# A transformer layer with routed experts on one core: the expert stage moved one batch step earlier, and the sums of the expert outputs moved to VectorE

## The chip, the core and the metric

The kernel runs on one core of a Trainium2 chip. The metric is the device time of one execution in microseconds; for each kernel several executions are timed and the median is given. One more execution is recorded by the hardware profiler; its own time and the span of its instructions are given beside the median.

## What is computed

The input has 8 batches of 1024 tokens of 128 numbers. For each token, with `xn` the layer-normed input:

```python
x  = L0_attn_src
xn = layernorm(x)
out = x + attn_block(xn) + experts(xn)
# attn_block(s): x = s + linear_attention(layernorm(s)); return x + gelu(layernorm(x) @ w1 + b1) @ w2 + b2
# experts(s): the 2 best of 8 gates per token; each chosen expert: swiglu(dense_1) then dense_2;
#             the two outputs are added with softmax weights
```

The attention is linear (features elu + 1, 16 heads of 8), so that one 128x128 product of keys and values per batch is all that a batch's tokens share. Everything is float32; the larger products are made of three products of float32r parts (a "high" part and the rest).

## The kernel before, in words

All of it is one program with an order written out by hand for each of the five engines, which meet at semaphores. It has four stages.

In the first stage all 8 batches are loaded and normed, transposed into `aT_all`, and gated. From the gates VectorE works out the two best experts of each token and a slot for each (token, expert) pair in a list in HBM, `expert_rows`.

The second stage is a pipeline of batch steps. `pe_step(b, ff, att, proj)` (L1251) and its twins `act_step` (L552) and `dve_step` (L1004) hold, for a step b, three pieces of three batches, interleaved: the feed-forward block of batch b (`ff`), the attention of batch b + 1 (`att`) and the projection of queries, keys and values of batch b + 2 (`proj`). A whole step has all three. `MID = NBATCH - 2` (L57) says how many whole steps stand in front of the experts: the loops over `range(-1, MID)` run steps -1 to 5 (L598, L1054, L1325). Beside these steps GpSimd scatters the 8192 rows into `expert_rows` (`scatter_rows`, L404 to L408): 64 instructions for the first choice and 64 for the second, each of 128 rows, one after the other.

The third stage is the experts: 71 tiles of 256 rows, each of one expert. SyncE loads the weights (`load_weights`, L252) and rows (`load_rows`, L264) by register values. The first weights of `w2_ring` wait for all splits of the tokens (`aT_split`), since the ring lies in the memory of `aT_all`; the first rows wait until all scatters have landed (L265 to L269). For each tile TensorE transposes the rows (`rows_up`, L1328), ScalarE (`high_x`, L601) and VectorE (`low_x`, L1057) part them, TensorE makes the two products up (`expert_up`, L1337; L1347 and L1357) and one down (`expert_down`, L1363; L1371), and GpSimd scatters the output rows to `expert_out` (L434), at index `token` for the first choice and `token + 8192` for the second.

The fourth stage is what is left of the batch steps (L639, L1085, L1390): step 6 (feed-forward of batch 6 with attention of batch 7, no projection) and step 7 (feed-forward of batch 7). Beside it the expert outputs are loaded in token order (`load_y`, L310), first choices over `aT_all`, second choices over `xn_rows`, and added to `x_all`. For batches 2 to 5 (`PAIRS`, L208) GpSimd adds the two outputs (`sum_y`, L439) and VectorE adds the sum; for the other four VectorE makes both adds (`add_y`, L990). Finished batches are stored by SyncE (`store`, L319).

The order on VectorE in a step, which the change touches, is `mask_kv` and `divide` of batch b + 1 (its attention), then what stands in `more`, then the residual of the first half of the feed-forward (`add_ff(b, 0)`), `split_a` of batch b + 2, then `after_attention`, `second_norm` (a Newton iteration of small operations, with `add_ff(b, 1)` inside) of batch b + 1, the features of batch b + 2, and `add_x1`. In step 7 the adds of batches 2 to 7 come first:

```python
if b == NBATCH - 1:
    for y in range(2, b):
        add_y(y, (s("res_done"), 2 * y + 2))
    add_y(b, (s("x1_added"), b + 1))
    dve.wait_ge(s("sum_done"), NBATCH)
```

On TensorE the order in a step is: two products up of the feed-forward (`ff_up`, L1232), `kv_acc` (L1177), two more up, `attend` (L1186, which waits for `mask_kv`), `ff_down` of the first half (L1247), `trans_y` (L1193), four up, `out_proj` (L1201), `ff_down` of the second half (which waits for `add_ff(b, 0)`), the projections of batch b + 2, and `trans_b` (L1212, which waits for `bb`, the end of `second_norm`).

Buffers of the steps serve the experts too: rows go to `xg_first`, `ek` and `x1`, output rows to `bb`, so that a step behind the experts must not write these before the last output rows have been scattered (`back_dma`).

Of the kernel before, what the change touches and what calls it, by code (L numbers as in the profile page):

```python
# [12 lines left out]
ALU = mybir.AluOpType  # L13
# [18 lines left out]
def layer_kernel(nc, x, wqkv, wo, w1, w2, wgate, vecs, ew1, ew2g, erow, out):  # L32
    NBATCH, SEQ, D = x.shape
# [22 lines left out]
    DT = 5  # L56
    MID = NBATCH - 2  # L57
    NB = 4
# [10 lines left out]
    with ExitStack() as ctx:  # L69
# [137 lines left out]

        PAIRS = range(2, 6)  # L208
        UP_BANKS = ((5, 7, 6, 7), (6, 7, 6, 7))
# [9 lines left out]
        def _(sp):  # L219
# [32 lines left out]
            def load_weights(n, e):  # L252
                u = n % RW
                free_wait(sp, s("w1_low"), n - RW + 1)
                sp.dma_start(ew_ring[:, u, :], ew1[bass.ds(e, 1)].rearrange("a p f -> (a p) f")).then_inc(ew_in[u], 16)
                free_wait(sp, s("d2_done"), n - RW + 1)
                if n == 0:
                    sp.wait_ge(s("aT_split"), NG)
                sp.dma_start(w2_ring[:, u, :], ew2g[bass.ds(e, 1)].rearrange("a p f -> (a p) f"))\
                    .then_inc(ring_in[u], 16)  # L260
                sp.dma_start(br_ring[0:3, u, :], brow[:, bass.ds(e, 1), :].rearrange("k a f -> k (a f)"))\
                    .then_inc(ring_in[u], 16)

            def load_rows(n, j):  # L264
                u = n % RX  # L265
                if n == 0:
                    sp.wait_ge(s("pad_dma"), 16 * (NE + 1))
                    for q in range(4):
                        sp.wait_ge(list_dma[q], list_count(q, LISTS))  # L269
                if n == RX // 3:  # L270
                    sp.wait_ge(s("kf_ready"), NG)
                if n == 2 * RX // 3:
                    sp.wait_ge(s("x1_added"), MID + 1)
                if n >= RX:
                    for t in range(2):
                        m = n - RX
                        sp.wait_ge(back_dma[m % 2 * 2 + t], 16 * (m // 2 + 1))
                sp.dma_start(xg[u].rearrange("p t w -> p (t w)"),
                             xs_v[bass.ds(j, 1)].rearrange("a p w -> (a p) w")).then_inc(rows_in[u], 16)
# [34 lines left out]
            sp.wait_ge(s("x1_ready"), 2 * MID + 2)  # L314
            for b in range(NBATCH - 1):
                for k in range(2):
                    load_y(k, b)

            def store(b):  # L319
                sp.wait_ge(s("sum_done"), b + 1)  # L320
                sp.dma_start(out_v[:, b], x_all[:, b * TPB:(b + 1) * TPB, :]).then_inc(s("out_dma"), 16)
            for b in range(2):
                store(b)
            sp.wait_ge(s("x1_ready"), NG)
            for k in range(2):
                load_y(k, NBATCH - 1)
            for b in range(2, NBATCH - 1):
                store(b)
# [7 lines left out]
        def _(pool):  # L336
# [101 lines left out]

            def sum_y(b):  # L439
                for k in range(2):  # L440
                    pool.wait_ge(y_in[k][b], 16)
                y0 = yc[0][:, b * TPB:(b + 1) * TPB, :]
                g.tensor_tensor(y0, y0, yc[1][:, b * TPB:(b + 1) * TPB, :], ALU.add).then_inc(s("pair_done"), 1)
            for b in PAIRS:
                sum_y(b)

        @block.scalar
        def _(act):
# [74 lines left out]
            def elu_k(b, h):  # L523
                gi = 2 * b + h
                act.wait_ge(s("kv_done"), gi + 1)
                free_wait(act, s("kf_ready"), gi - 1)
                kv = banks[:, 2 * h:2 * h + 2, :].rearrange("p a (c n) -> p (a c) n", n=2 * D)
                a.activation(ek[:, h], kv[:, :, 0:D], ACT.Relu, scale=-1.0).then_inc(s("ke1"), 1)
                free_wait(act, s("kvacc_done"), b)
                a.activation(vv[:, h, :, 0:D], kv[:, :, D:2 * D], ACT.Copy).then_inc(s("v_ready"), 1)  # L530
                act.wait_ge(s("ke1"), gi + 1)
                a.activation(ek[:, h], ek[:, h], ACT.Exp, scale=-1.0).then_inc(s("ke_ready"), 1)
# [19 lines left out]
            def act_step(b, ff, att, proj, more, split):  # L552
                if ff:
                    gelus(b, 0)
                if proj:
                    for h in range(2):
                        high_a(b + 2, h)
                for y in more:
                    rows_norm(y)
                if att:  # L560
                    for h in range(2):
                        evac_y(b + 1, h)
                if ff:
                    gelus(b, 1)
                if split:
                    for n in range(PRE):
                        high_w(n)
                if proj:
                    a.activation(warm[:, 0:1], cols[:, 0:1], ACT.Exp)
                    elu_q(b + 2, 0)  # L570
                    elu_k(b + 2, 0)
                    elu_q(b + 2, 1)
                if att:
                    evac_b(b + 1, 0)
                if proj:
                    elu_k(b + 2, 1)
                if att:
                    evac_b(b + 1, 1)

            def high_w(n):  # L580
                u = n % RW
                act.wait_ge(ew_in[u], 16 * (n // RW + 1))
                if n == 0:
                    act.wait_ge(s("aT_split"), NG)
                free_wait(act, s("v_done"), n - RS + 1)
                a.activation(w1_split[:, n % RS, 0, :], ew_ring[:, u, :], ACT.Copy).then_inc(s("w1_high"), 1)  # L586
# [39 lines left out]
            for n in range(2):  # L626
                high_x(n)
            for n in range(NM + 1):
                if n < NM:
# [8 lines left out]

            for b in range(MID, NBATCH):  # L639
                act_step(b, True, b + 1 < NBATCH, False, (), False)  # L640

        @block.vector
        def _(dve):
# [89 lines left out]

            def split_rows():
                n3 = 3 * NE
                dve.wait_ge(s("er_in"), 48)
# [4 lines left out]
                v.tensor_tensor(er_rest[0:n3, :], er_raw[0:n3, :], er_part[0:n3, 0, :], ALU.subtract)\  # L741
                    .then_inc(s("er_step"), 1)
                dve.wait_ge(s("er_step"), 3)
                v.tensor_copy(er_part[0:n3, 1, :], er_rest[0:n3, :]).then_inc(s("er_step"), 1)
# [245 lines left out]
            def add_y(b, after):  # L990
                dve.wait_ge(*after)
                xb = x_all[:, b * TPB:(b + 1) * TPB, :]
                if b in PAIRS:
                    dve.wait_ge(s("pair_done"), b - PAIRS[0] + 1)
                    v.tensor_tensor(xb, xb, yc[0][:, b * TPB:(b + 1) * TPB, :], ALU.add).then_inc(s("sum_done"), 1)  # L995
                    return
                halves[0] += 1
# [6 lines left out]
            def dve_step(b, ff, att, proj, more, split):  # L1004
                if att:
                    mask_kv(b + 1)
                if att:
                    for h in range(2):
                        divide(b + 1, h)
                if b == NBATCH - 1:  # L1010
                    for y in range(2, b):
                        add_y(y, (s("res_done"), 2 * y + 2))
                    add_y(b, (s("x1_added"), b + 1))
                    dve.wait_ge(s("sum_done"), NBATCH)
                if more:
# [3 lines left out]
                if b == MID:  # L1019
                    for y in range(2):  # L1020
                        add_y(y, (s("res_done"), 2 * y + 2))
                    for q in range(4):
                        dve.wait_ge(back_dma[q], 16 * ((NM - q // 2 + 1) // 2))
                if proj:
                    for h in range(2):
                        split_a(b + 2, h)
# [16 lines left out]
                if att:  # L1043
                    split_b(b + 1, 1)
                    add_x1(b + 1)

            def low_w(n):
# [4 lines left out]

            rest = {0: second_best, 1: second_slots, 2: table_ends, 3: table_places, 4: split_rows}
            for b in range(-1, MID):  # L1054
# [21 lines left out]
            for n in range(2):  # L1076
                low_x(n)
            for n in range(NM):
                limit(n)
# [5 lines left out]
            for b in range(MID, NBATCH):  # L1085
                dve_step(b, True, b + 1 < NBATCH, False, None, False)

        @block.tensor
        def _(pe):
# [238 lines left out]
            def rows_up(n):  # L1328
                if n == 0:
                    pe.wait_ge(s("kf_ready"), NG - 1)  # L1330
                pe.wait_ge(rows_in[n % RX], 16 * (n // RX + 1))
# [5 lines left out]
            def expert_up(n):  # L1337
# [4 lines left out]
                if n == 0:  # L1342
                    pe.wait_ge(s("kf_ready"), NG)
                free_wait(pe, s("sg_ready"), n - 1)
# [5 lines left out]
                if n == 0:  # L1350
                    pe.wait_ge(s("qf_ready"), NG)
                if n == 1:
# [37 lines left out]
            for b in range(MID, NBATCH):  # L1390
                pe_step(b, True, b + 1 < NBATCH, False)

# [35 lines left out]
```

## Time and profile before

| | |
|---|---|
| median of 3 runs | 523.38 us (522.61 to 524.26) |
| the profiled execution | 524.08 us |
| its span, first to last instruction | 522.3 us |
| mean granted clock of TensorE | 0.967 of 2.4 GHz |
| busy: TensorE / VectorE / ScalarE / GpSimd | 467.0 / 394.1 / 326.9 / 354.9 us |

The span is the time in which instructions ran; what lies around it (524.08 - 522.3) is start and end of the program. Busy time of an engine is a sum over the whole span and says nothing of where it was the one that others waited for; for that the windows, the waits and the timeline are read.

### The profile page before, as it was taken

The numbers are of one execution on the slowest core, as the hardware profiler recorded it, in microseconds if no ns is written. First come the engines' busy times: TensorE is split into PE (matmuls) and PEld (weight loads), VectorE is DVE, ScalarE is ACT, GpSimd is POOL, SyncE is SP. The second block draws the span as 40 slices with busy tenths as digits, with TensorE's granted clock in tenths as the row PEclk, the third lists the DMA queues.
The fourth block names the chain that finished last, engine by engine and source line by source line (L and its number), as shares of the span: only waits on it lengthen the run. The fifth ranks groups of instructions, "written<-read, shape, count | busy, mean of one in ns | idle before, by whom it ended". The sixth has DMA issues, their size and how long they took to land. (4 is left out here: it accounts for less than half of the span.)

```text
span 522.3 us, 11682 instructions
## 1 busy us (share of the span) xinstructions
PE 467.0 (89%) x3569; PEld 429.6 (82%) x3586; DVE 394.1 (75%) x957; ACT 326.9 (63%) x744; POOL 354.9 (68%) x349
## 2 busy tenths in 40 slices
PE   2599488899999999999699999999999999999566
PEld 2488377788888888888599999999999999998555
DVE  5984877986959787766677777777787778764984
ACT  2398646775656566566567766777777677773132
POOL 8599577777787777770068778777777786773510
PEclk9999688999999999999799999999999999999969
DMA  7400011111131111214167686777687776824964
GB/s 248 148 3 1 6 53 52 48 53 53 58 125 53 49 56 52 72 53 135 51 175 225 190 251 194 241 204 240 201 247 204 231 224 193 251 90 149 399 248 173
DMA packets 47192, 74.42 MB, mean 142 GB/s; under 512 B 9197, under 2 KB 29561, under 8 KB 47130
## 3 DMA queue, kind: packets, MB, share of 16 engines
q1 hardware_dynamic: 38490, 56.62, 35.4%
q0 software_dynamic: 8640, 17.06, 9.5%
q8 instruction: 29, 0.48, 0.4%
q14 instruction: 33, 0.27, 0.2%
HBM read 51.17 MB, written 23.39 MB: 143 GB/s over the span
## 5 line engine op out<-in xcount | busy, mean ns | idle before, releaser
L406 POOL DMA_INDIRECT expert_rows<-xn_rows,slot_u x128 | 130.1, 1017 | 44.7 <-issue 42.3
L434 POOL DMA_INDIRECT expert_out<-bb,xg_first x48 | 56.1, 1169 | 46.2 <-ACT bb L621 29.2
L1371 PE MATMUL banks<-w_ring,hs 128*128 128x128 f32 x568 | 82.9, 282 | 0.5 <-DVE hs L1073 0.5
L1050 DVE TENSOR_TENSOR w_split<-ew_ring,w_split 128x512 fp32r<-128x512 f32 x71 | 49.1, 693 | 39.8 <-ACT w_split L586 39.6
L1371 PEld LDWEIGHTS banks<-w_ring,hs 128*128 128x128 f32 x568 | 75.3, 193 | 1.6 <-DVE hs L1073 0.7
L1357 PE MATMUL banks<-xT_p,w_split 128*128 128x256 f32 x426 | 72.5, 299 | 0.0
L1347 PE MATMUL banks<-xT_p,w_split 128*128 128x256 f32 x426 | 69.4, 299 | 2.8 <-DVE xT_p L1060 2.8
L434 POOL DMA_INDIRECT expert_out<-bb,ek x48 | 55.8, 1163 | 16.2 <-issue 10.7
L434 POOL DMA_INDIRECT expert_out<-bb,x x46 | 52.9, 1149 | 14.3 <-issue 11.3
L1357 PEld LDWEIGHTS banks<-xT_p,w_split 128*128 128x128 f32 x426 | 62.4, 196 | 0.0
L610 ACT ACTIVATE ysb<-banks,w_ring 128x256 f32<-128x256 f32 x142 | 60.0, 483 | 3.9 <-PE banks L1347 3.7
L1247 PEld LDWEIGHTS banks<-w_s,hh 128*128 128x128 f32 x512 | 59.7, 192 | 0.7
L1247 PE MATMUL banks<-w_s,hh 128*128 128x128 f32 x512 | 59.7, 275 | 0.4
L1232 PE MATMUL banks<-bT_p,w_p 128*128 128x512 f32 x192 | 54.8, 421 | 5.8 <-ACT hh L549 3.2
L1347 PEld LDWEIGHTS banks<-xT_p,w_split 128*128 128x128 f32 x426 | 56.3, 193 | 3.9 <-issue 3.1
L1073 DVE SCALAR_TENSOR_TENSOR hs<-ysb,vm 128x512 f32<-128x512 f32 x71 | 49.2, 693 | 6.5
L549 ACT ACTIVATE hh<-banks,cols 128x512 f32<-128x512 f32 x64 | 42.9, 687 | 15.9 <-PE banks L1232 15.0
L1066 DVE TENSOR_SCALAR vm<-banks 128x512 f32<-128x512 f32 x71 | 48.4, 682 | 5.1 <-PE banks L1359 5.1
L1232 PEld LDWEIGHTS banks<-bT_p,w_p 128*128 128x128 f32 x192 | 34.0, 194 | 18.4 <-issue 7.7
L586 ACT ACTIVATE w_split<-ew_ring 128x512 fp32r<-128x512 f32 x71 | 44.7, 630 | 6.3 <-DMA ew_ring<-in_ew 6.2
L1359 PE MATMUL banks<-ones_b,br_ring 128*128 128x256 bf16 x142 | 40.6, 286 | 0.0
L1373 PE MATMUL banks<-br_ring,ones_b 128*128 128x128 bf16 x142 | 31.1, 219 | 0.0
(213 smaller groups left out, 924.5 us busy)
## 6 DMA issues: line engine op xcount, KB each, us to landing
ew_ring<-in_ew SPq DMA_DIRECT2D x71, 256.0 KB
w_ring<-in_ew2g SPq DMA_DIRECT2D x71, 129.0 KB
x_all<-in_src SPq DMA_DIRECT2D x8, 512.0 KB, 4.3
aT_all<-expert_out SPq DMA_DIRECT2D x8, 512.0 KB, 9.7
xn_rows<-expert_out SPq DMA_DIRECT2D x8, 512.0 KB, 10.4
out<-x_all SPq DMA_DIRECT2D x7, 512.0 KB, 3.0
xg_first<-expert_rows SPq DMA_DIRECT2D x24, 132.0 KB
ek<-expert_rows SPq DMA_DIRECT2D x24, 132.0 KB
```

Of the source, the lines that this page charges most:

```text
L406: g.indirect_dma_start(xs, bass.IndirectOffsetOnAxis(ap=index, axis=0), src, None)\
L434: g.indirect_dma_start(ye, bass.IndirectOffsetOnAxis(ap=xg[n % RX][:, t, D:D + 1].bitcast(U32), axis=0), yo[:, n % RY, t, :], None, bounds ...
L586: a.activation(w1_split[:, n % RS, 0, :], ew_ring[:, u, :], ACT.Copy).then_inc(s("w1_high"), 1)
L610: last = a.activation(sg[:, n % 2, f * MT:(f + 1) * MT], banks[:, 2 + n % 2, f * MT:(f + 1) * MT], ACT.Gelu_apprx_sigmoid, bias=w2_ring[:, ...
L1050: v.tensor_tensor(w1_split[:, n % RS, 1, :], ew_ring[:, n % RW, :], w1_split[:, n % RS, 0, :], ALU.subtract).then_inc(s("w1_low"), 1)
L1066: v.tensor_scalar(vm[:, n % 2, :], banks[:, 4 + n % 2, :], 1.0 + LIMIT, 1.0 - LIMIT, ALU.min, ALU.max)\
L1073: v.scalar_tensor_tensor(hs[:, n % 2, :], sg[:, n % 2, :], GATED_LIMIT, vm[:, n % 2, :], ALU.min, ALU.mult).then_inc(s("hs_ready"), 1)
L1232: last = mm(banks[:, UP_BANKS[h][f], :], w1_p[:, w_, f * P:(f + 1) * P], bT_p[:, h, x_, :], start=(i == 0), stop=(i == 2))
L1247: last = mm(banks[:, 5, t * D:(t + 1) * D], hh[:, f, t * P:(t + 1) * P], w2_s[:, f, :], start=False, stop=(f == NF - 1 and t == GT - 1))
L1347: last = mm(banks[:, 2 + n % 2, f * MT:(f + 1) * MT], w1_split[:, n % RS, w_, f * P:(f + 1) * P], xT_p[:, n % RT, x_, :], start=(i == 0), ...
L1357: mm(banks[:, 4 + n % 2, f * MT:(f + 1) * MT], w1_split[:, n % RS, w_, FE + f * P:FE + (f + 1) * P], xT_p[:, n % RT, x_, :], start=(i == 0 ...
L1371: mm(banks[:, 6 + n % 2, t * D:(t + 1) * D], hs[:, n % 2, c * MT + t * P:c * MT + (t + 1) * P], w2_ring[:, u, c * D:(c + 1) * D], start=(c ...
```

## The change

One whole step fewer stands in front of the experts: `MID` becomes 5, so that steps -1 to 4 run ahead and steps 5, 6 and 7 behind, step 5 with its projection of batch 7. The waits of the expert stage for splits, features and keys count up to batch 6 (`QN` = 14 of 16 halves). The parts of batch 7's tokens (`high_a`, `split_a`) must be made before the experts' buffers overwrite `aT_all`; they stand between the first two tiles' rows and the expert loop. `split_rows` (the parts of the expert bias rows), which had step 4's place on VectorE, is cut in two and done in steps 2 and 3 behind the tables. `elu_k` of batch 7 waits until the output rows are scattered. GpSimd adds nothing; VectorE makes all 16 adds: batches 0 and 1 at the end of step 5, batches 2 and 3 ahead of `add_ff` in step 6 and batch 4 at its end, batches 5, 6 and 7 in step 7. The loads of the outputs of batches 6 and 7 each wait for their batch's `x1`, and stores go between them.

```diff
-    MID = NBATCH - 2
+    MID = NBATCH - 3
+    QN = 2 * MID + 4
...
-        PAIRS = range(2, 6)
+        ADDS = {MID: ((), (0, 1)), MID + 1: ((2, 3), (4,)), MID + 2: ((5, 6, 7), ())}
...
                 if n == 0:
-                    sp.wait_ge(s("aT_split"), NG)
+                    sp.wait_ge(s("aT_split"), QN)
...
                 if n == RX // 3:
-                    sp.wait_ge(s("kf_ready"), NG)
+                    sp.wait_ge(s("kf_ready"), QN)
...
-            for b in range(NBATCH - 1):
+            for b in range(MID + 1):
                 for k in range(2):
                     load_y(k, b)
...
-            for b in range(2):
-                store(b)
-            sp.wait_ge(s("x1_ready"), NG)
-            for k in range(2):
-                load_y(k, NBATCH - 1)
-            for b in range(2, NBATCH - 1):
+            left = 0
+            for b in range(MID + 1, NBATCH):
+                sp.wait_ge(s("x1_ready"), 2 * b + 2)
+                for k in range(2):
+                    load_y(k, b)
+                for y in ADDS[b - 1][0] if b - 1 > MID else ADDS[MID][1]:
+                    store(y)
+                    left = y + 1
+            for b in range(left, NBATCH - 1):
                 store(b)
...
-            def sum_y(b):
-                for k in range(2):
-                    pool.wait_ge(y_in[k][b], 16)
-                y0 = yc[0][:, b * TPB:(b + 1) * TPB, :]
-                g.tensor_tensor(y0, y0, yc[1][:, b * TPB:(b + 1) * TPB, :], ALU.add).then_inc(s("pair_done"), 1)
-            for b in PAIRS:
-                sum_y(b)
...
             def elu_k(b, h):
                 gi = 2 * b + h
+                if b == MID + 2:
+                    for q in range(4):
+                        act.wait_ge(back_dma[q], 16 * ((NM - q // 2 + 1) // 2))
...
             for n in range(2):
                 high_x(n)
+            for h in range(2):
+                high_a(MID + 2, h)
...
             for b in range(MID, NBATCH):
-                act_step(b, True, b + 1 < NBATCH, False, (), False)
+                act_step(b, True, b + 1 < NBATCH, b + 2 < NBATCH, (), False)
...
-                if b == NBATCH - 1:
-                    for y in range(2, b):
-                        add_y(y, (s("res_done"), 2 * y + 2))
-                    add_y(b, (s("x1_added"), b + 1))
-                    dve.wait_ge(s("sum_done"), NBATCH)
+                if b >= MID:
+                    for y in ADDS[b][0]:
+                        add_y(y, (s("x1_added"), y + 1) if y == b else (s("res_done"), 2 * y + 2))
+                    if b == NBATCH - 1:
+                        dve.wait_ge(s("sum_done"), NBATCH)
...
                 if b == MID:
-                    for y in range(2):
-                        add_y(y, (s("res_done"), 2 * y + 2))
                     for q in range(4):
                         dve.wait_ge(back_dma[q], 16 * ((NM - q // 2 + 1) // 2))
-                if proj:
+                if proj and b != MID:
                     for h in range(2):
                         split_a(b + 2, h)
...
                     add_x1(b + 1)
+                if b >= MID:
+                    for y in ADDS[b][1]:
+                        add_y(y, (s("res_done"), 2 * y + 2))
...
-            rest = {0: second_best, 1: second_slots, 2: table_ends, 3: table_places, 4: split_rows}
+            rest = {0: second_best, 1: second_slots, 2: ends_and_rows, 3: places_and_rows}
...
             for n in range(2):
                 low_x(n)
+            for h in range(2):
+                split_a(MID + 2, h)
...
             for b in range(MID, NBATCH):
-                pe_step(b, True, b + 1 < NBATCH, False)
+                pe_step(b, True, b + 1 < NBATCH, b + 2 < NBATCH)
```

Here `ends_and_rows` is `table_ends` followed by the first three operations of `split_rows`, and `places_and_rows` is `table_places` followed by its last four. The same waits of ScalarE and TensorE for `aT_split`, `kf_ready` and `qf_ready` take `QN` for `NG`, and the loop over the last steps on VectorE takes `b + 2 < NBATCH` for `False` as on the other two.

## Rows read from the trace of the kernel before

**Rows 1.** Windows around the experts: length, busy of each engine, granted clock, DMA share, GB/s
```profile
249.00:254.40 5.40, 0.74 (x5) 0.44 (x5) 5.40 (x9) 4.22 (x9) 0.00 (x0) 0.92 0.18 52
254.40:260.20 5.80, 5.79 (x27) 5.52 (x28) 2.35 (x5) 2.41 (x6) 0.00 (x0) 0.50 0.20 67
...
490.90:500.40 9.50, 0.00 (x0) 0.00 (x0) 8.79 (x21) 0.00 (x0) 5.83 (x3) 0.76 1.01 385
```

**Rows 2.** Timeline of TensorE: start, length, line, operation, tiles, count, idle before
```profile
79.81 1.12 PE L1212 MATMUL banks<-ident,bb 128*128 128x128 f32 x4 [2.94 <-DVE bb L972]
...
194.79 1.80 PE L1232 MATMUL banks<-bT_p,w_p 128*128 128x512 f32 x6 [0.47 <-DVE qf L782]
...
222.17 1.79 PE L1232 MATMUL banks<-bT_p,w_p 128*128 128x512 f32 x6 [0.49 <-DVE qf L782]
...
227.40 2.12 PE L1186 MATMUL banks<-kvz,qf 128*128 128x144 f32 x16
...
254.41 1.62 PE L1347 MATMUL banks<-xT_p,w_split 128*128 128x256 f32 x6 [2.21 <-DVE xT_p L1060]
```

**Rows 3.** The scatter, L406: its own view, then its group on the page
```profile
L406 POOL DMA_INDIRECT expert_rows<-xn_rows,slot_u x128: 954/966/2060, 63.3 to 233.3; - x128
...
DMA to landing us min/median/max: 2.3/2.3/4.4
...
L406 POOL DMA_INDIRECT expert_rows<-xn_rows,slot_u x128 | 130.1, 1017 | 44.7 <-issue 42.3
```

**Rows 4.** Timeline of SyncE's queue: the first load of expert rows
```profile
244.00 1.66 SPq L278 DMA_DIRECT2D xg_first<-expert_rows  x3
```

**Rows 5.** DMA issues: size of one, median us from issue to landing
```profile
expert_rows<-pad_rows SPq DMA_DIRECT2D x9, 132.0 KB, 2.8
```

**Rows 6.** Groups of VectorE's adds, 476 to 523: busy us, mean ns
```profile
L1002 DVE TENSOR_TENSOR x_all<-x_all,xn_rows 128x1024 f32<-128x1024 f32 x4 | 4.9, 1225 | 0.1
L999 DVE TENSOR_TENSOR x_all<-x_all,aT_all 128x1024 f32<-128x1024 f32 x4 | 4.9, 1220 | 0.0
L995 DVE TENSOR_TENSOR x_all<-x_all,aT_all 128x1024 f32<-128x1024 f32 x4 | 4.6, 1220 | 0.0
```

**Rows 7.** Timeline of VectorE in step 5
```profile
224.55 1.22 DVE L985 TENSOR_TENSOR x_all<-x_all,x 128x1024 f32<-128x1024 f32 x1
226.18 0.35 DVE L799 SCALAR_TENSOR_TENSOR kv_part<-bv_rows,banks 128x128 f32<-128x128 f32 x1 [0.41 <-PE banks L1177]
...
238.61 0.69 DVE L926 TENSOR_TENSOR x<-banks,xn_rows 128x512 f32<-128x512 f32 x1 [3.38 <-PE banks L1201]
...
245.63 2.14 DVE L972 TENSOR_SCALAR bb<-x,mv,newt 128x128 f32<-128x128 f32 x8
```

**Rows 8.** Windows around the end of step -1
```profile
78.00:80.00 2.00, 0.20 (x1) 0.20 (x2) 1.90 (x9) 0.22 (x1) 1.42 (x2) 0.85 0.10 34
...
82.00:84.00 2.00, 2.00 (x11) 1.82 (x11) 1.20 (x3) 1.52 (x4) 1.39 (x3) 0.79 0.10 34
```

**Rows 9.** Timeline of VectorE in step 6
```profile
486.21 0.69 DVE L926 TENSOR_TENSOR x<-banks,xn_rows 128x512 f32<-128x512 f32 x1
...
489.72 2.35 DVE L658 SCALAR_TENSOR_TENSOR part<-part 128x8 f32<-128x8 f32 x1
...
493.21 2.35 DVE L964 SCALAR_TENSOR_TENSOR newt<-newt 128x8 f32<-128x8 f32 x1
...
496.40 1.63 DVE L963 TENSOR_TENSOR newt<-newt 128x8 f32<-128x8 f32 x1
...
499.30 2.14 DVE L972 TENSOR_SCALAR bb<-x,mv,newt 128x128 f32<-128x128 f32 x8 [0.27 <-DVE newt L965]
```

**Rows 10.** Timeline of GpSimd in step 6
```profile
489.71 2.35 POOL L443 TENSOR_TENSOR aT_all<-aT_all,xn_rows 128x1024 f32<-128x1024 f32 x1 [0.46 <-DMA xn_rows<-expert_out]
493.20 4.81 POOL L443 TENSOR_TENSOR aT_all<-aT_all,xn_rows 128x1024 f32<-128x1024 f32 x2 [1.15 <-DMA xn_rows<-expert_out]
```

**Rows 11.** Timeline of TensorE: the last ff_down of step 7
```profile
515.21 0.39 PE L1242 MATMUL banks<-bias,ones_b 128*128 128x512 bf16 x1 [1.04 <-DVE x_all L938]
```

More of the change, by code:

```diff
@@ L583, in high_w @@
                 if n == 0:
-                    act.wait_ge(s("aT_split"), NG)
+                    act.wait_ge(s("aT_split"), QN)
                 free_wait(act, s("v_done"), n - RS + 1)
@@ L732, in fold_parts, with split_rows_high @@
                     .then_inc(s("parts_ready"), 1)
-            def split_rows():
-                n3 = 3 * NE
+            n3 = 3 * NE
+            def split_rows_high():
                 dve.wait_ge(s("er_in"), 48)
@@ L742, in split_rows, with split_rows_low @@
                     .then_inc(s("er_step"), 1)
+            def split_rows_low():
                 dve.wait_ge(s("er_step"), 3)
@@ L992, in add_y @@
                 xb = x_all[:, b * TPB:(b + 1) * TPB, :]
[L993 to L996, printed above, removed]
                 halves[0] += 1
@@ L1019, in dve_step @@
                 if b == MID:
-                    for y in range(2):
-                        add_y(y, (s("res_done"), 2 * y + 2))
                     for q in range(4):
                         dve.wait_ge(back_dma[q], 16 * ((NM - q // 2 + 1) // 2))
-                if proj:
+                if proj and b != MID:
                     for h in range(2):
@@ L1051, in low_w, with ends_and_rows, places_and_rows @@
                                 ALU.subtract).then_inc(s("w1_low"), 1)
-            rest = {0: second_best, 1: second_slots, 2: table_ends, 3: table_places, 4: split_rows}
+            def ends_and_rows():
+                table_ends()
+                split_rows_high()
+            def places_and_rows():
+                table_places()
+                split_rows_low()
+            rest = {0: second_best, 1: second_slots, 2: ends_and_rows, 3: places_and_rows}
             for b in range(-1, MID):
@@ L1085, in _ @@
             for b in range(MID, NBATCH):
-                dve_step(b, True, b + 1 < NBATCH, False, None, False)
+                dve_step(b, True, b + 1 < NBATCH, b + 2 < NBATCH, None, False)
         @block.tensor
@@ L1329, in rows_up @@
                 if n == 0:
-                    pe.wait_ge(s("kf_ready"), NG - 1)
+                    pe.wait_ge(s("kf_ready"), QN - 1)
                 pe.wait_ge(rows_in[n % RX], 16 * (n // RX + 1))
@@ L1342, in expert_up @@
                 if n == 0:
-                    pe.wait_ge(s("kf_ready"), NG)
+                    pe.wait_ge(s("kf_ready"), QN)
                 free_wait(pe, s("sg_ready"), n - 1)
@@ L1350, in expert_up @@
                 if n == 0:
-                    pe.wait_ge(s("qf_ready"), NG)
+                    pe.wait_ge(s("qf_ready"), QN)
                 if n == 1:
```

## The prediction

> **What bounds the kernel now.** I read the profile page for the outline: TensorE is the busiest engine in every stage, so a change pays where TensorE stands still, or where it moves work onto or off the path that TensorE waits on. Then the windows, to find where TensorE stands still around the experts. There are two places [rows 1]: between the last whole step and the first expert (249.0 to 254.4, 0.74 us busy of 5.4) and in the last step but one (490.9 to 500.4, nothing busy in 9.5 us), each followed by a stretch at the lower clock, 1.2 GHz (0.50 in the expert stretch from 254.4 to 260.2). Then the timeline of TensorE: a whole step starts with the first feed-forward product of L1232, at 194.79 and again at 222.17, so a whole step costs 27.38 us, and the first expert product starts at 254.41 [rows 2]. Between them TensorE hardly stands still: the wait ahead of such a step is under half a microsecond.
>
> The third view is GpSimd's scatter of the expert rows: 128 instructions back to back, the last starting at 233.3, each landing about 2.3 us after its issue [rows 3]. The load of the first expert rows waits for all 128 (L264 to L269). SyncE issues it at 244.00 in the kernel before, and not because of the scatter: it came to it late, behind the expert weights, which wait for the last split of step 5 [rows 4]. So the experts start some 8 us after the scatter would let them, and step 5 is what holds them.
>
> **The change, part by part.** The terms are in us, against the profiled span of 522.3 us; the profiled execution took 524.08, and the median of the runs shown is 523.38, 0.70 less. I add the sum of the terms to that median.
>
> *Step 5 goes behind the experts.* Step 4 then ends where step 5 now begins, at 222.17 [rows 2]. The weights wait for 14 splits instead of 16, so they are issued a step earlier, and SyncE stands at the rows long before the scatter is through. The scatter isn't touched. Its last landing is 233.3 + 2.3 = 235.6; a load of 132 KB of pad rows takes 2.8 from issue to landing [rows 5], so rows are in SBUF at about 238.5. Behind that come two transposes, ScalarE's copy and VectorE's rest, about 1.6 together by estimate from their neighbours, and the first expert product starts at 240.1 instead of 254.41: **-14.3**. It would be 239.5 if the scatter's landing and the load run together a little better, 241.5 if the 2.3 counts from the end of the instruction: -14.9 to -12.9. The rest of the 27.4 us that were moved becomes idle TensorE time ahead of the experts. The two high parts and two low parts of batch 7 (high_a, split_a) now stand between the rows of tile 1 and the first swish; they run beside expert product 0, which is at the lower clock: 0.
>
> *The same step, behind the experts,* is the same TensorE program with the same waits: **+27.4** (it could be 27 if the wait for the first gelu overlaps, 28 if the output rows of the last expert delay it).
>
> *split_rows is cut in two* and goes from step 4 to steps 2 and 3, with its three bias DMAs on SyncE, which then stand a step earlier in that queue, ahead of weights that wait anyway. Its VectorE operations there come ahead of add_ff. Even if they delayed TensorE, steps 2 to 4 now have over 13 us of slack before the scatter is through: 0. That cover would be gone only if the scatter were not the last thing.
>
> *Adds of batches 0 and 1 at the end of step 5.* Four adds of 128x1024 cost 4.9 (two pairs of 1.22 and 1.225, [rows 6]). They stand behind add_x1 and ahead of mask_kv of batch 7. In the steps before the experts, add_x1 starts at 224.55, mask_kv starts at 226.18 after 0.41 of idle, and TensorE's attend product, which needs it, starts at 227.40 [rows 2, 7]. mask_kv is three small operations, some 0.7 in all by estimate from the 0.35 of the first, so it is done 0.5 ahead of attend. So of that 4.9 about 0.4 is free and 0.5 more is slack, and attend is late by **+3.9** (3.4 to 4.5). Queued on TensorE behind attend are ff_down and all the rest of the step, and nothing can pass it. The expert outputs for these adds are in SBUF by then: they come a whole step later after the experts than now, where the adds of batches 0 and 1 find their data (L999 has 0.0 of idle ahead of it, [rows 6]).
>
> *The clock after that wait.* TensorE is idle there for some 3.8 us. The nearest row is the idle time of 2.94 before 79.81 [rows 2], after which TensorE ran at 1.2 GHz up to about 82.8 (a mean of 0.79 over 82 to 84 is 0.84 us at 0.50, [rows 8]), 3.0 us that do 1.5 us of work: **+1.5**. None at all if the clock falls too late to meet the work: 0; as long as after the 5.8 us from 254.4 [rows 1]: +2.9.
>
> *Adds of batches 2 and 3* stand in step 6 behind divide and ahead of add_ff. TensorE needs add_ff only for the second ff_down, and VectorE is needed for after_attention; by the distances in a whole step VectorE is done some 1.6 us before that: 0. If that cover is gone, each 1 us more costs 1.
>
> *No sums on GpSimd.* In the last step but one, VectorE's small operations on 128x8, which take 0.17 each, take 2.35, 2.35 and 1.63 in three places, at 489.72, 493.21 and 496.40 [rows 9]. GpSimd's adds run 489.71 to 492.06 and 493.20 to 498.01 [rows 10]: the first two stalls begin within 0.01 of a GpSimd add, the third ends with one. From the first add of after_attention to the start of bb it takes 486.21 to 499.30, 13.09; in a step before the experts the same stretch takes 238.61 to 245.63, 7.02 [rows 7, 9]. TensorE stands still until the first half of bb, at 500.4 [rows 1], so this is on the path: **-6.1** (-4.5 if the final step then waits for something else, -6.5 if idle between them goes too). Late next is the chain of adds in the last step.
>
> *The last step's adds.* Now: four single adds (4.6) and two pairs, 9.5 in all; then: four pairs, 9.8 (batch 4's stand at the end of step 6, in the same queue) [rows 6]. They end just ahead of add_ff, for which TensorE now waits 1.04 [rows 11], so this is on the path: **+0.2** (0 to 0.5).
>
> *The clock of the two restarts*, at the first expert and in the last step, is already paid for in the kernel before: idle of 5.4 and 9.5 become some 16 and 3. The half clock of 5.8 after the first could shrink toward the 3.0 of [rows 8]: **-0.5** (-1.8 to +1.0).
>
> Sum: -14.3 + 27.4 + 3.9 + 1.5 - 6.1 + 0.2 - 0.5 = **+12.1**. The span becomes 534.4, the profiled execution 536.2, the median 523.38 + 12.1 = **535.5**. The price is simple: a step of 27.4 moves, and only 14.3 of it fits into the place it leaves.
>
> **The rivals.** *The wait at mask_kv is hidden.* If TensorE is itself late there, held by the queries of batch 7 or the gelus, the 3.9 and its 1.5 go: 530.1. For it: idle of 0.41 shows that VectorE isn't always last. Against: the adds take ten times that. It decides if attend starts less than 5.5 after the step. Chance 0.10.
>
> *The slow small operations come from the loads, not from GpSimd.* From 490.9 to 500.4 the DMA engines were full (1.01) [rows 1] beside the stalls. If that slows VectorE, the stalls move to step 5's second norm, beside which the loads of batches 0 to 5 would now run, and TensorE waits for bb there as well: some 5.5 of the gain are given back, 541.0. Against it: the stalls begin and end with GpSimd's instructions [rows 9, 10], while loads ran throughout. The Trainium skill (SBUF — State Buffer, Who interferes with whom) is on this side: a VectorE instruction with two SBUF inputs and a GpSimd instruction that reads SBUF hold a shared port in turn, whoever is first, while DMA never contends with an engine. By that rule the sum is the forecast's 535.5, by the other cause 541.0; these traces bear the rule out, with 2.35 beside 2.35. Chance 0.10.
>
> *On the other side: the scatter doesn't hold the experts.* If the rows could be loaded as soon as step 4 ends, the first product would start at about 227, the move would gain 27.4 as it costs 27.4, and the rest, 3.9 + 1.5 - 6.1 + 0.2 - 0.5, makes -1.0: 522.4, not slower. The last landing would have to come 13 us earlier. Against: 128 instructions at the fastest duration, 954 ns, instead of the mean that the page's 130.1 us make, 1017 ns, would save 128 x 0.063 = 8 us [rows 3], and nothing in the change touches them. The point from which it turns is a first expert product before 229. Chance 0.04.
>
> **How the numbers follow.** The forecast has 0.76, and its bounds, not all at one end together, give 531.5 to 539.5. The range takes in both near rivals but for the far edge of the second: 530.0 to 540.0. Below 0.3% (1.6 us, about what a measurement here can tell from no change) lies only the third rival, which splits between same and faster: slower 0.96, same 0.02, faster 0.02.
>
> **What would show it.** In the changed kernel: TensorE idle from about 222 to 240 with the last scatter still at 233; the first expert product at 240; from there on the experts as now; four adds ahead of mask_kv at the end of the first step behind, with TensorE idle near 3.8 us before attend; second_norm with no operation over 0.7 us; no GpSimd add. Wrong would be a first product before 236 or after 244, an attend that isn't late, or small VectorE operations of 2 us beside loads.

## The result and the profile after

The changed kernel takes 537.85 us (median of 4 runs, 535.34 to 540.05) against 523.0 of the kernel before on the same chip; the ratio on record is 1.0303 with a 95% interval of 1.0268 to 1.0337 (that of these two medians is 1.0284). By the medians it is slower by 14.85, where 12.1 were forecast. The profiled execution took 537.91, with a span of 535.7.

First the timeline of TensorE in the changed kernel, at the places that answer to [rows 2] and [rows 11] (start, length, line, operation, count, idle ahead):

```profile
218.53 0.60 PE L1224 MATMUL banks<-ident,bb 128*128 128x128 f32 x4
238.76 1.18 PE L1346 MATMUL banks<-ident,xg_first 128*128 128x128 f32 x4 [19.63 <-DMA xg_first<-expert_rows]
240.56 1.62 PE L1359 MATMUL banks<-xT_p,w_split 128*128 128x256 f32 x6 [0.62 <-DVE xT_p L1070]
...
455.94 0.94 PE L1244 MATMUL banks<-bT_p,w_p 128*128 128x512 f32 x3
...
483.37 1.80 PE L1244 MATMUL banks<-bT_p,w_p 128*128 128x512 f32 x6 [0.64 <-DVE qf L787]
...
492.41 3.49 PE L1198 MATMUL banks<-kvz,qf 128*128 128x144 f32 x16 [3.64 <-DVE kvz L808]
...
513.58 2.14 PE L1224 MATMUL banks<-ident,bb 128*128 128x128 f32 x8 [3.32 <-DVE bb L977]
...
528.57 0.39 PE L1254 MATMUL banks<-bias,ones_b 128*128 128x512 bf16 x1 [1.87 <-DVE x_all L943]
```

Five starts tell the whole story. Step 4 ends at 219; TensorE then stands still for 19.63 us until the rows are in; the first expert product comes at 240.56; step 5 begins at 455.94 and costs 27.43 (to 483.37); attend follows its step by 9.04 instead of 5.23; the wait for bb is 3.32 instead of the 9.5 of [rows 1].

What held the rows is seen in the scatter's own view and in SyncE's queue, which answer to [rows 3, 4]:

```profile
L411 POOL DMA_INDIRECT expert_rows<-xn_rows,slot_u x128: 954/963/1998, 62.2 to 234.1; - x128
```

```profile
236.56 1.37 SPq L280 DMA_DIRECT2D xg_first<-expert_rows  x3
```

The last scatter starts at 234.1, and SyncE, which now stands ready, issues the first load 2.5 later, not at 244.00. TensorE has the rows 2.2 after that, at 238.76.

VectorE around the two places where the adds were moved (it answers to [rows 7, 9]):

```profile
485.75 1.22 DVE L990 TENSOR_TENSOR x_all<-x_all,x 128x1024 f32<-128x1024 f32 x1
486.88 1.22 DVE L1000 TENSOR_TENSOR x_all<-x_all,aT_all 128x1024 f32<-128x1024 f32 x1
...
490.53 1.22 DVE L1003 TENSOR_TENSOR x_all<-x_all,xn_rows 128x1024 f32<-128x1024 f32 x1
491.67 0.34 DVE L804 SCALAR_TENSOR_TENSOR kv_part<-bv_rows,banks 128x128 f32<-128x128 f32 x1
...
505.40 0.69 DVE L931 TENSOR_TENSOR x<-banks,xn_rows 128x512 f32<-128x512 f32 x1 [2.53 <-PE banks L1213]
...
512.41 2.14 DVE L977 TENSOR_SCALAR bb<-x,mv,newt 128x128 f32<-128x128 f32 x8
...
527.82 0.69 DVE L943 TENSOR_TENSOR x_all<-x_all,banks 128x512 f32<-128x512 f32 x1
```

The four adds stand between add_x1 (485.75) and mask_kv (491.67) with no idle. From the first add of after_attention to bb it takes 505.40 to 512.41, 7.01, with nothing held up. The 2.53 of idle ahead of 505.40 shows that the adds of batches 2 and 3 are hidden.

The windows give the clock behind the wait at mask_kv (granted clock is the seventh figure, ahead of the DMA share and GB/s):

```profile
492.00:494.00 2.00, 1.59 (x9) 1.59 (x10) 0.36 (x3) 0.00 (x0) 0.00 (x0) 0.80 0.64 262
494.00:496.00 2.00, 2.00 (x9) 1.91 (x9) 1.53 (x4) 0.00 (x0) 0.00 (x0) 0.50 0.00 0
496.00:498.00 2.00, 2.00 (x16) 1.91 (x16) 1.93 (x4) 0.00 (x0) 0.00 (x0) 0.85 0.00 0
```

The 0.80 over the first two microseconds is 0.8 us at half the clock, so the clock falls at about 493.2, when attend has run for 0.8 us. Attend takes 3.49 instead of 2.12, and the lower level lasts until about 496.6 (0.85 over the last window).

### The profile page after: what moved, and what is told of

Its sections match the earlier page's. It is cut to its first block and busy times, and to the rows that moved or that the text cites. A ratio compares the mean times of both kernels' runs of the same rounds, so it can differ in the third digit from the quotient of the medians.

```text
span 535.7 us, 11704 instructions
## 1 busy us (share of the span) xinstructions
PE 467.2 (87%) x3586; PEld 426.9 (80%) x3586; DVE 394.3 (74%) x961; ACT 327.2 (61%) x744; POOL 345.4 (64%) x345
## 5 line engine op out<-in xcount | busy, mean ns | idle before, releaser
L411 POOL DMA_INDIRECT expert_rows<-xn_rows,slot_u x128 | 131.5, 1027 | 45.2 <-issue 43.6
L439 POOL DMA_INDIRECT expert_out<-bb,xg_first x48 | 56.2, 1172 | 31.2 <-ACT bb L621 14.2
L439 POOL DMA_INDIRECT expert_out<-bb,ek x48 | 54.5, 1135 | 15.9 <-issue 12.3
L1070 DVE TENSOR_TENSOR xT_p<-banks,xT_p 128x256 fp32r<-128x256 f32 x71 | 29.7, 418 | 15.9 <-ACT xT_p L604 15.9
```

Source lines behind the costliest of these rows:

```text
L411: g.indirect_dma_start(xs, bass.IndirectOffsetOnAxis(ap=index, axis=0), src, None)\
L439: g.indirect_dma_start(ye, bass.IndirectOffsetOnAxis(ap=xg[n % RX][:, t, D:D + 1].bitcast(U32), axis=0), yo[:, n % RY, t, :], None, bounds ...
```

## The experiments

All ratios are against the kernel before. Nine kernels were run.

**All adds on VectorE, six whole steps.** One part of the change alone.

```diff
-        PAIRS = range(2, 6)
+        PAIRS = range(0)
```

> The kernel before with six whole steps ahead, and all sixteen adds on VectorE; GpSimd adds nothing. Theory (GpSimd's adds hold VectorE's small operations up): second_norm of batch 7 has no operation over 0.7 us, from the first add of after_attention to bb takes 7.0 us instead of 13.1 (-6.1); the chain of adds in the last step grows by four adds of 1.22 (+4.9): -1.2 us, 0.998 of before. Rival (the loads of the expert outputs slow VectorE): the loads run as before, so the three stalls stay, and only +4.9 comes: 1.009.

Measured: 1.0033 (1.0015 to 1.0051).

```profile
484.74 0.68 DVE L926 TENSOR_TENSOR x<-banks,xn_rows 128x512 f32<-128x512 f32 x1
...
491.98 2.14 DVE L972 TENSOR_SCALAR bb<-x,mv,newt 128x128 f32<-128x128 f32 x8 [0.27 <-DVE newt L965]
```

The window of this stretch (the last two figures are the DMA share and GB/s), then TensorE's last ff_down:

```profile
484.70:492.00 7.30, 4.29 (x38) 4.06 (x36) 6.45 (x31) 0.00 (x0) 0.00 (x0) 0.99 1.03 417
```

```profile
512.93 0.61 PE L1242 MATMUL banks<-bias,ones_b 128*128 128x512 bf16 x1 [6.12 <-DVE x_all L938]
513.33 4.88 PE L1247 MATMUL banks<-w_s,hh 128*128 128x128 f32 x32
```

The stalls are gone with the sums while the loads are still there, at a DMA share of 1.03: the stretch takes 7.24 instead of 13.09. So the loads aren't their cause. The time is nonetheless not lower. The longer chain of adds makes TensorE wait 6.12 us ahead of the last ff_down (1.04 before), and that ff_down then runs partly at the lower clock (granted 0.50 until about 515.7), 4.88 instead of the usual 3.73. The expectation had the longer chain, but not this clock behind it.

**GpSimd's sums put back into the changed kernel.**

```diff
+        PAIRS = range(2, 6)
...
+            for b in PAIRS:
+                sum_y(b)
```

VectorE's `add_y` takes the single add for these batches again.

> The changed kernel with GpSimd's four sums (batches 2 to 5) put back, VectorE then makes one add for each of these. The outputs land from about 466 on, so the sums fall beside second_norm of batch 6 in the first step behind the experts. Theory (GpSimd's adds cause the stalls): small operations of over 2 us appear there, bb of batch 6 comes 4 to 6 us later and TensorE waits for it, less two adds (2.4) on the chain of the last step: 2 to 4 us above the changed kernel, 1.033 to 1.038 of before. Rival (the loads cause them): the changed kernel has the loads there as well and showed no stall, so none comes, and the time falls by 2.4 to 1.026.

Measured: 1.041 (1.0364 to 1.0457). GpSimd and, in the same stretch, VectorE, then TensorE:

```profile
474.92 2.36 POOL L449 TENSOR_TENSOR aT_all<-aT_all,xn_rows 128x1024 f32<-128x1024 f32 x1 [12.57 <-DMA xn_rows<-expert_out]
477.70 6.98 POOL L449 TENSOR_TENSOR aT_all<-aT_all,xn_rows 128x1024 f32<-128x1024 f32 x3 [0.42 <-DMA xn_rows<-expert_out]
```

```profile
475.94 1.36 DVE L665 TENSOR_TENSOR part<-stats 128x8 f32<-128x8 f32 x1
...
477.79 2.32 DVE L672 SCALAR_TENSOR_TENSOR mv<-part 128x8 f32<-128x8 f32 x1
480.14 2.27 DVE L967 TENSOR_SCALAR newt<-mv 128x8 f32<-128x8 f32 x1
482.45 2.26 DVE L968 TENSOR_SCALAR newt_i<-newt 128x8 int32<-128x8 int32 x1
```

```profile
486.39 1.62 PE L1179 MATMUL banks<-aT_p,wqkv_p 128*128 128x512 f32 x3 [6.55 <-DVE x_all L952]
```

The stalls come back in the second norm of batch 6, four of them for the four sums. Two of the stalled operations, L967 and L968, read only one tensor in SBUF. By the ratios this costs 5.6 us over the changed kernel (0.0107 of 523) where 2 to 4 were expected; the intervals allow 4 as well. The wait was another one than expected: TensorE stands still for 6.55 us for the residual of the feed-forward (`add_ff`), which lies inside that norm, and not for bb.

**The adds of batches 0 and 1 earlier, in the changed kernel.**

```diff
-        ADDS = {MID: ((), (0, 1)), ...}
+        ADDS = {MID: ((), ()), ...}
...
                 if b == MID:
+                    for y in range(2):
+                        add_y(y, (s("res_done"), 2 * y + 2))
```

> The changed kernel with the adds of batches 0 and 1 behind the first add_ff of step 5, where VectorE stands still for 4.75 us, instead of the end of that step. Theory (these adds hold mask_kv and so TensorE): attend of batch 7 starts 5.2 us after its step instead of 9.0, no lower clock behind it: -3.8 - 1.8 = -5.6 us against the changed kernel, 1.019 of before. Rival (the wait is TensorE's or ScalarE's own, or the outputs haven't landed by then): attend is late all the same, -1 us or less, 1.028 or more.

Measured: 1.0226 (1.019 to 1.0261).

```profile
485.83 1.80 PE L1246 MATMUL banks<-bT_p,w_p 128*128 128x512 f32 x6 [0.63 <-DVE qf L787]
...
491.07 2.12 PE L1200 MATMUL banks<-kvz,qf 128*128 128x144 f32 x16
```

Attend follows its step by 5.24, at full clock, as a step ahead of the experts does. The wait at mask_kv was these adds. By the ratios it gained 4.0 us (0.0077 of 523) rather than 5.6; the intervals allow both. In the profiled execution the first expert product came 1.6 us later than in the changed kernel's, at 242.19. That isn't this edit's doing: the last scatter had started 1.4 later, at 235.5, ahead of all that the edit touches.

**GpSimd's sums held back.** The kernel before, with two sums beside bb and one left to VectorE.

```diff
-        PAIRS = range(2, 6)
+        PAIRS = range(2, 5)
...
             for b in PAIRS:
+                if b == PAIRS[1]:
+                    pool.wait_ge(s("newton"), 12 * NBATCH)
                 sum_y(b)
```

> The kernel before with GpSimd summing three batches instead of four, 2 as now, 3 and 4 only when the Newton iteration of batch 7 is through; VectorE makes both adds of batch 5. Theory (only VectorE operations with two operands in SBUF are held up, and only beside a GpSimd add): no stall in second_norm (-6.1), one more add on the chain (+1.2), the two sums run beside bb and split_b: -4.5 to -4.9 us, 0.991 of before. Rival (GpSimd's add holds bb as well, whose eight operations read SBUF once): bb is late by some 2 to 4.7 us: -2.5 to 0, 0.995 to 1.000.

Measured: 1.0003 (0.9975 to 1.0032).

```profile
490.69 4.63 POOL L443 TENSOR_TENSOR aT_all<-aT_all,xn_rows 128x1024 f32<-128x1024 f32 x2 [4.81 <-DVE newt L967]
```

```profile
490.88 6.07 DVE L974 TENSOR_SCALAR bb<-x,mv,newt 128x128 f32<-128x128 f32 x8 [0.27 <-DVE newt L967]
```

This theory fell, and the expectation's rival (0.995 to 1.000) came in. The eight operations of bb take 6.07 instead of 2.14 beside the two sums, although each reads one tensor in SBUF. Here the move of GpSimd's adds only moved the stall.

**Eight scatters more, in both kernels.** They repeat rows that have just been written.

```diff
+        MORE = 8
-        LISTS = 2 * NT
+        LISTS = 2 * NT + MORE
...
+            for r in range(MORE):
+                c = NT - MORE + r
+                scatter_rows(2 * NT + r, xn_rows[:, c, :], slot_u[:, 1, c:c + 1])
```

> The changed kernel with eight scatters more behind the 128 (the last eight of the second choice once more, the same rows to the same places), and the loads of the rows wait for them too. Theory (the scatter sets when the experts start): each costs 1.27 us, the first expert product comes 10.2 us later, at about 250.8, and the whole time rises by as much: 1.050 of before. Rival (weights, features or SyncE's queue hold the start): the first product moves by less than 2 us, 1.034 or less.

Measured: 1.0455 (1.0424 to 1.0485).

```profile
251.35 1.62 PE L1363 MATMUL banks<-xT_p,w_split 128*128 128x256 f32 x6 [0.69 <-DVE xT_p L1074]
```

> The kernel before with the same eight scatters more. Theory (there the scatter has 8 us of slack and step 5 covers it): the last lands at about 245.8, the rows at 248.6, still ahead of the transposes at 251.5; no difference, 1.000 of before (0.997 to 1.003). Rival (the scatter sets the start there too): the first product 10 us later, 1.019.

Measured: 0.9996 (0.9974 to 1.0018).

```profile
248.10 0.87 PE L1338 MATMUL banks<-ident,xg_first 128*128 128x128 f32 x4 [2.87 <-DMA xg_first<-expert_rows]
250.67 1.62 PE L1351 MATMUL banks<-xT_p,w_split 128*128 128x256 f32 x6 [1.70 <-DVE xT_p L1064]
```

In the changed kernel the first product moves by 10.8 (240.56 to 251.35), as the last scatter's start does (234.1 to 244.8). The ratio moves by 0.0152, 8.0 us, less than the 1.050 expected; the profiled execution (550.22) is the slowest of the four, so the usual shift may be under 10.8. In the kernel before, the time doesn't change, though by now TensorE waits for the rows there too (2.87), which the expectation had not: the eight scatters use up the slack. So the scatter bounds the start of the experts with five steps ahead and not with six.

**split_rows moved, alone.** The kernel before with `rest = {0: second_best, 1: second_slots, 2: ends_and_rows, 3: places_and_rows}`.

> The kernel before with only split_rows cut in two and done in steps 2 and 3. Theory: hidden under TensorE in both steps, 1.000 of before (0.997 to 1.003). Rival (the operations ahead of add_ff hold the projections up): 1.5 to 3 us more, 1.003 to 1.006.

Measured: 0.9992 (0.9974 to 1.001). It costs nothing even where the scatter gives it no cover.

**Six steps, all adds on VectorE, a bank of its own for the last half.**

```diff
+        def down_bank(b, h):
+            return 4 if b == NBATCH - 1 and h == 1 else 5
...
+                bank = down_bank(b, h)
-                if h == 0:
+                if h == 0 or bank == 4:
                     pe.wait_ge(s("gelu_done"), gi * NF + 1)
```

`ff_down` writes and `add_ff` reads `banks[:, bank]` in the place of `banks[:, 5]`, and `PAIRS` is empty.

> The kernel before with all adds on VectorE, and in the last step the second half of ff_down accumulates in bank 4, so that it needn't wait until add_ff has read bank 5. Theory (in the last step VectorE's adds are the chain, and TensorE's 4 us behind them are there only because of the shared bank): ff_down starts as soon as its gelus are done, beside the adds, and add_ff of the second half follows the first at once: -5.5 us against the same kernel with the shared bank, 0.992 to 0.994 of before. Rival (the end is TensorE's or the store's): -1 us or less, 1.001 to 1.003.

Measured: 516.88 us, 0.9908 (0.9884 to 0.9933).

```profile
504.62 0.39 PE L1246 MATMUL banks<-bias,ones_b 128*128 128x512 bf16 x1
504.85 3.73 PE L1251 MATMUL banks<-w_s,hh 128*128 128x128 f32 x32
```

```profile
508.99 1.23 DVE L1005 TENSOR_TENSOR x_all<-x_all,xn_rows 128x1024 f32<-128x1024 f32 x1
510.25 1.29 DVE L941 TENSOR_TENSOR x_all<-x_all,banks 128x512 f32<-128x512 f32 x2
```

The last ff_down runs beside the adds, at full clock, and both residuals follow the adds at once. This version beats both kernels, and it keeps six whole steps. It takes up half of the change, the adds on VectorE. The bank was not run by itself, with GpSimd's sums; as TensorE's wait ahead of that ff_down is 1.04 there [rows 11], it would give about 1 us by estimate, of the 4.8 gained here (0.0092 of 522).

**Five steps with all that helps:** the early adds and the bank of its own together.

> The changed kernel with the adds of batches 0 and 1 behind the first add_ff of step 5 and with the second half of the last ff_down in bank 4: the best that I can make of five whole steps. Theory (what is left of the loss is the moved step, 27.4 us, against the 14 us that its place gives back): -4 to -4.8 us against the same kernel with the shared bank, 1.013 to 1.015 of before, and over 10 us above six steps with the same tail. Rival (the moved step costs little and the tail was the loss): 1.005 or less.

Measured: 1.013 (1.0072 to 1.0188). With the same bank edit, five steps ahead of the experts stand 0.0222 (11.6 us) above six. The two profiled executions show what makes it up: the moved step costs 27.68 (453.26 to 480.94), the first expert product comes 13.41 earlier (251.42 to 238.01), the expert stage is 0.38 longer (215.25 against 214.87), and the steps behind are 3.25 shorter (44.56 against 47.81 from step 6 to the end). So the loss that stays is the moved step's.

## Why the prediction was right, and by what it was short

**The direction and the mechanism.** The moved step costs 27.43 (forecast 27.4), and its place gives back only what the scatter allows. The two runs with eight scatters more show that bound. Of the third rival, that the scatter doesn't hold the experts, nothing is left.

**The wait at mask_kv and the clock behind it.** Attend was late by 3.81 (9.04 less 5.23), forecast 3.9. From its start to the following transposes of ysb at 499.93 it took 7.5 instead of 5.74 (227.40 to 233.14 in step 5 of the kernel before): 1.8 for the clock, forecast 1.5. The first rival was wrong: the run with the early adds takes the wait away.

**The sums off GpSimd.** From after_attention to bb 7.01 instead of 13.09: -6.08, forecast -6.1. The second rival, that the loads cause the stalls, fell in the run with all adds on VectorE. The Trainium skill's rule (SBUF — State Buffer, Who interferes with whom) held, but the forecast told only one half of it. The same section also counts tensor_scalar among the operations that can go into a mode in which they take the shared port with one input. The traces agree that such operations are held up: L967 took 2.27 with the sums put back, and bb 6.07 with the sums held back. Which mode they ran in, no run here shows.

**The last step.** From the start of bb to the end of the span it takes 23.3 instead of 23.0: forecast +0.2. TensorE's wait there grew from 1.04 to 1.87.

**The term that was mis-sized** is, as far as the traces tell, the first, -14.3 for the start of the experts. In the two profiled executions it is -13.85 (254.41 to 240.56). There the first product came 0.5 after the forecast 240.1, and part of that closeness is luck: the last scatter started 0.8 later than in the kernel before, while the rows took 2.2 from issue to TensorE and not 2.8, a figure that [rows 5] gives for writes into `expert_rows` and not for loads from it.

But the execution that gave the 254.41 was itself late there. Its first whole step started at 82.89; in the ten other profiled executions it started between 79.20 and 80.81. The first expert products of four of these with six steps ahead came at 250.50, 252.42, 252.15 and 251.42; with 254.41 that is a mean of 252.2. Four with five steps ahead gave 240.56, 239.09, 242.19 and 238.01, a mean of 240.0. The place gives back 12.2, not 14.3. (The two runs with eight scatters more are left out of these means.) With that, the forecast's sum is +14.2, and 14.85 were measured. This is an estimate from one execution of each of nine kernels, which lie up to 4 us apart; no kernel was profiled twice. The medians agree with it: the two profiled spans differ by only 13.4, and the profiled execution of the kernel before took 524.08, 1.1 above its median of 523.0. In the row that gave the term, [rows 2], nothing showed it; the row of a step at the beginning beside another execution's would have.

**The clock of the restarts** (-0.5) shortened, and by more than forecast: the third tile's product up starts 6.4 after the first (240.56 to 246.97), where it took 7.5 in the kernel before (254.41 to 261.92). But the expert stage as a whole, from its first product to the next batch step, took 215.38 against 215.23. What took the gain away stands late in the stage, on ScalarE and TensorE:

```profile
410.84 0.63 ACT L586 ACTIVATE w_split<-ew_ring 128x512 fp32r<-128x512 f32 x1 [1.99 <-DMA ew_ring<-in_ew]
```

```profile
412.78 0.95 PE L1359 MATMUL banks<-xT_p,w_split 128*128 128x256 f32 x6 [1.02 <-DVE xT_p L1070]
```

ScalarE waits 1.99 for a load of expert weights, and two tiles (408.03 to 411.37 to 415.59) take 3.34 and 4.22 instead of 2.97, 1.6 more in all. The three other executions with five steps that are named above have such a wait of TensorE at 410 to 415 as well, of 1.1 to 1.7; the five with six steps have none between 400 and 440. Why these loads come late is not settled by these runs.

One reading in the forecast was too wide, though nothing in the sum hangs on it: TensorE isn't the busiest engine in every stage. In the first 30 us of the kernel before it is busy for 13.4 us and VectorE for 23.2.

## What to carry to other kernels

Before a piece of work is moved out from in front of a stage, find what else that stage waits for, and count only the time down to the next of these; here 27.4 us were moved and, by estimate, 12 came back. A term that comes from one start time in one execution should be set against the same row of a second one, above all where it is the largest of the sum. When two parts of a change pull apart, run each with the other part undone: the adds were the good half, and they paid only once the bank that tied TensorE to them was a second one.

## What the runs showed of the hardware

Beside an add of GpSimd on 128x1024, VectorE's operations with a single tensor in SBUF are held up as well: two TENSOR_SCALAR on 128x8 took 2.27 and 2.26 instead of 0.17, and eight on 128x128 took 6.07 instead of 2.14. And the wait of 6.12 ahead of the last ff_down cost more than its length: the granted clock was 0.50 for the first part of that ff_down, which took 4.88 for what takes 3.73 at 2.4 GHz.
